# A fused two-layer decoder kernel on 8 cores: the 58 matmuls of constants left out

### What is the reference?

```python
x = x + L0_xattn(layernorm(x), ctx_512, ...)   # self attention + FFN, then cross attention + FFN
x = x + L0_ffn(layernorm(x), ...)              # 8 experts, top 2, gelu, hidden 512
x = x + L1_xattn(layernorm(x), ctx_512, ...)   # cross attention, 16 heads of 8
x = x + L1_ffn(layernorm(x), ...)              # 8 experts, the best one, gelu, hidden 512
return x                                       # x: (16, 56, 128), ctx_512: (16, 1500, 64), float32
```

### Which lines change?

The method `keep_clock` and its ten calls in TensorE's program are left out, 26 + 3 + 2 + 2 + 4 + 2 + 5 + 3 + 9 + 2 = 58 matmuls. The rest of the program of each engine stays as it is.

```diff
-    def keep_clock(self, bank, n):
-
-        some = self.minus_half[:, 0:1].broadcast_to([128, 128])
-        for _ in range(n):
-            self.nc.tensor.matmul(self.ps[:, bank, 0:128], some, some, start=True, stop=True, skip_group_check=True)
...
             pe.wait_ge(vec_ready, 1)
-            K.keep_clock(0, 26)
             pe.wait_ge(consts_loaded, 16)
             ln_xy.pe(pe)
...
             ln_x2.pe(pe)
-            K.keep_clock(6, 3)
             xl0.pe_queries(pe, 0)
...
             xa0_out.pe(pe)
-            K.keep_clock(2, 2)
             bg.pe(pe, 1)
             ln3b.pe(pe)
-            K.keep_clock(2, 2)
             ff2.pe(pe)
             ff2_out.pe(pe)
             bg.pe(pe, 1)
-            K.keep_clock(2, 4)
             ln_m0.pe(pe)
 
             pe.wait_ge(bg.high_done, n_y + 2)
-            K.keep_clock(2, 2)
             moe0.pe(pe)
             xl1.pe_bias(pe)
-            K.keep_clock(1, 5)
             ln_x3.pe(pe)
-            K.keep_clock(1, 3)
             xl1.pe_queries(pe)
...
             xa1_out.pe(pe)
-            K.keep_clock(0, 9)
             ln_m1.pe(pe)
-            K.keep_clock(0, 2)
             moe1.pe(pe)
```

### What does the profiler show before the change?

One profiled execution on the slowest core, in us unless ns is written; L12 is line 12 of the kernel. 1 busy time (PEld: TensorE's weight loads), 2 busy tenths in 40 slices (PEclk: granted clock), 3 DMA queues, 4 the chain that ended last, 5 costly groups with the idle time before them and its releaser, 6 DMA issues.

```text
span 216.6 us, 4181 instructions; the slowest of 8 cores (214.4 to 216.6 us)
## 1 busy us (share of the span) xinstructions
PE 195.3 (90%) x1663; PEld 140.7 (65%) x1663; DVE 114.5 (53%) x252; ACT 115.1 (53%) x275; POOL 53.6 (25%) x51
## 2 busy tenths in 40 slices
PE   8868699978999999999996799996699999989995
PEld 8853555956764544544445689974377777668994
DVE  4268533698857565750114336138897987024422
ACT  2127558616665545646434356542367686880762
POOL 5159436122009997000000140016000000001200
PEclk9999769999999999999999999999999999999999
DMA  6999180000000089994991000059800000000000
GB/s 120 248 317 343 48 257 10 5 0 2 3 0 0 0 185 208 222 199 125 321 327 49 2 0 3 0 174 303 303 0 3 0 3 0 5 3 0 3 0 11
DMA packets 3601, 20.57 MB, mean 95 GB/s; under 512 B 545, under 2 KB 1045, under 8 KB 2431
## 3 DMA queue, kind: packets, MB, share of 16 engines
q1 hardware_dynamic: 3583, 20.32, 33.7%
HBM read 15.65 MB, written 0.06 MB: 73 GB/s over the span
## 4 chain that ended last, share of the span: by engine, by line
PE 72%; DVE 12%; POOL 5%; DMA 4%; ACT 3%; issue 2%; SPq 1%; DVEq 0%; ACTq 0%
PE ps L986 10%; PE ps L647 8%; PE ps L979 7%; PE ps L1252 7%; PE ps L1243 6%; PE ps L1173 6%; PE ps L1187 5%; DVE xa_MX L771 5%; PE ps L980 4%; DMA arena<-in_ctx 4%; PE ps L505 3%; PE ps L225 2%; PE ps L917 2%; PE ps L494 2%; PE ps L117 2%
## 5 line engine op out<-in xcount | busy, mean ns | idle before, releaser
L748 ACT ACTIVATE arena<-ps 125x448 f32<-125x448 f32 x96 | 49.8, 542 | 32.2 <-PE ps L980 22.2
L781 DVE TENSOR_REDUCE xa_MP<-ps 112x1 f32<-112x500 f32 x72 | 45.6, 674 | 15.1 <-PE ps L647 14.5
L183 POOL TENSOR_TENSOR ln_rstd<-ln_var,minus_half 112x1 f32<-112x1 f32 x9 | 5.7, 633 | 108.2 <-DVE ln_var L167 108.2
L1279 ACT ACTIVATE arena<-ps,consts 128x112 f32<-128x112 f32 x64 | 17.2, 359 | 11.8 <-PE ps L1252 11.8
L986 PE MATMUL ps<-arena,ytw 125*64 125x448 f32 x96 | 22.2, 559 | 0.0
L979 PE MATMUL ps<-Q,YH 128*125 128x448 f32 x48 | 20.6, 430 | 0.2 <-ACT arena L748 0.2
L1173 PE MATMUL ps<-Q,KS 128*125 128x224 f32 x96 | 20.0, 298 | 0.3 <-ACT arena L748 0.2
L979 PEld LDWEIGHTS ps<-Q,YH 128*125 128x125 f32 x48 | 8.9, 184 | 15.7 <-ACT arena L748 13.7
L117 PE MATMUL ps<-minus_half 128*128 128x128 f32 x116 | 17.8, 312 | 0.9 <-POOL euler L1507 0.9
L1173 PEld LDWEIGHTS ps<-Q,KS 128*125 128x125 f32 x96 | 15.0, 186 | 4.7 <-ACT arena L748 3.0
L117 PEld LDWEIGHTS ps<-minus_half 128*128 128x128 f32 x116 | 16.9, 228 | 1.5 <-POOL euler L1507 0.9
(11 more groups left out here) (168 smaller groups left out, 294.0 us busy)
## 6 DMA issues: line engine op xcount, KB each, us to landing
W<-in_w SPq DMA_DIRECT2D x4, 2048.0 KB
KS<-W SPq DMA_DIRECT2D x12, 375.0 KB, 6.7
V<-in_fold SPq DMA_DIRECT2D x1, 1280.0 KB, 15.9
arena<-in_a SPq DMA_DIRECT2D x2, 512.0 KB, 11.7
arena<-in_a SPq DMA_DIRECT2D x1, 1024.0 KB, 6.0
arena<-in_a SPq DMA_DIRECT2D x3, 256.0 KB, 8.8
arena<-in_ctxT SPq DMA_DIRECT2D x1, 750.0 KB, 12.2
arena<-in_ctx SPq DMA_DIRECT2D x1, 672.0 KB
```

The source lines that it names most:

```text
L748: nc.scalar.activation(K.PT[:, st % 2, i, :], K.ps[0:TT, self.SCORE_BANKS[n % 2], 0:UC], ACT.Exp, scale=self.scale).then_inc(self.exp_done, 1)
L781: nc.vector.tensor_reduce(K.xa_MP[0:BR, i:i + 1], K.ps[0:BR, self.MAX_BANKS[n % len(self.MAX_BANKS)], 0:KC], axis=AX.X, op=ALU.max).then_i ...
```

### How fast was the old version?

| what | before |
|---|---|
| time, median of 3 runs | 220.62 us (218.88 to 220.65) |
| the profiled execution's own time | 218.68 us |
| its span, slowest core (all cores) | 216.6 us (214.4 to 216.6) |
| mean granted TensorE clock by core | 0.976 to 0.992 |
| TensorE matmuls busy | 195.3 us (90%), 1663 records |
| VectorE, ScalarE, GpSimd busy | 53%, 53%, 25% |
| chain that ended last | TensorE 72%, VectorE 12%, GpSimd 5%, DMA 4% |
| constant matmuls (L117) | 116 records, 17.8 us busy |

### What was predicted before the run?

The prediction took TensorE to set most of the end, with 72% of the span in the chain that ended last. It summed 220.6 + 4.5 - 0.7 = 224.4 and predicted 224.2 us, range 218.5 to 229.0.

### Did it help?

The edit cost 2.2% of the run time.

The kernel without the 58 constant matmuls takes 224.75 us, the median of 4 runs (224.30 to 225.46), against 220.61 us (218.88 to 220.65), also of 4. The ratio is 1.0219, with a 95% interval of 1.0179 to 1.026: slower by 2.2%.

The account below looks back on a forecast made before the run.

Parts of the forecast that it names:

- The last gap: Before the last expert stage: without constants TensorE is busy some 0.65 of 3 us; clock falls, chance 0.6, costing 2.0 us.
- The gap at 143 to 147 us: Near the maxima of the second cross attention: clock falls, chance 0.8, half hidden under maxima, costing 1.3 us.
- The gap at 124 us: Around the first expert stage: TensorE less idle than at the other gaps; clock falls, chance 0.35, costing 1.2 us.
- The start: Through the first projections, scores and values: 2.3 and 2 us gained against 3 lost, much hidden; counted as 0.
- 2.3 us of earlier transposes: First layer norm: its output is ready at 7.43 us, its transpose starts behind the constants at 9.74; that delay goes.
- 3 us of low clock: Projections, scores and values of 9.7 to 21 us: about 6 us of matmuls run at the low level, +3 us.
- 2 us of a dip that goes: Low clock until about 31 us in the kernel before: later real work may fill this dip, worth -2 us.
- Time freed in the later gaps, 0.7 us: Places after the start: the next operand comes as the constants end; 0.7 us gained for all of them together.
- The strongest way to a faster kernel: Later gaps too short to lose the clock, start gains 2.3 and 2 us: about 217 us; faster by over 1%, chance 0.12.

### Why was the prediction right in its sum, and where its terms were off?

The kernel became slower because TensorE's clock falls from 2.4 to 1.2 GHz in the gaps around the layer norms, and comes back only after real work has run for some microseconds at half the pace. Behind the last gap the same 16 matmuls took 3.73 us at a granted clock of 0.50 instead of 2.02 at 1.00. With the 11 constants ahead of the last expert stage put back alone the clock stayed at 1.00 through that gap, the 16 took 2.02 us again and the kernel took 221.3 us instead of 224.75; with the 21 of the seven middle places back alone it took 222.2 us; with only the 26 at the start left out it took 220.15 us, as before (220.6).

The forecast was 224.2 us, against 224.75 measured. Its own sum came to 224.4, and would be 224.5 with 0.8 times half of 3.4 us as 1.4 and not 1.3; no reason is given for the 0.2 us less. That the sum came so close is in part luck: its terms were off by up to 0.7 us in both directions, and what they measured adds up to 5.1 us in the profiled executions, 4.1 by the medians. Step by step, in means over the cores of one execution of each kernel:

- **The last gap.** The forecast saw that real work fills some 0.65 of 3 us there, less than in a stretch of the kernel before that had lost the clock, and gave a fall a chance of 0.6 and a price of 3.4 us: 2.0 us. The busy share was 0.70 of 3.00 us. The fall came on all eight cores, and it cost 2.33 us on average. The chance was too low and, for the mean of the cores, the price too high; between the slowest cores, which make the time, the stage grew by 3.0 us. The clock stayed low for 6.8 us on four cores, whose last stage took about 20.5 us, and for 3.4 us on the other four, whose stage took about 19.0 us, against 17.4 before. A low stretch cost nearly half its length, 3.1 and 1.6 us.
- **The gap at 143 to 147 us.** Priced at 1.3 us, with half of it hidden under VectorE's maxima. It fell on all eight cores and the stretch to the values of the second cross attention grew by 0.70 us only. The price of a fall was about right: the four cores of the kernel before that kept the clock took 19.6 us for the stretch, the changed kernel's 20.8 to 21.0, so 1.2 us more. But the other four cores of the kernel before had already lost the clock near there, two at 146 to 150 and two at 151 to 158 us, and took 20.2 and 21.2 us, so there was less to lose. The forecast had no term for that.
- **The gap at 124 us.** Priced at 1.2 us, from a chance of 0.35, the least likely of the three. The stretch ahead of the first expert stage grew by 0.73 us and the stage itself by 0.99, 1.7 together. Five cores entered the stage with the clock falling and took 16.5 us for it instead of 14.94. The other three lost the clock before the stage and had it back by then; two of those, low from 117 to 127 us, needed 14.1 to 14.2 us to reach the stage instead of 12.1. Every core had the low clock on the way to the stage or in it, so the chance was too low and the term undersized.
- **The start.** Counted as 0, from 2.3 us of earlier transposes, 3 us of low clock and 2 us of a dip that goes. Zero is what came, within the spread: the first queries started 0.3 us later on average, where kernels with one and the same start differ by 0.7, and the kernel before stood at 40.37 us and the one that lacks only the 26 constants at 40.22. The parts were read from one core. The earlier transposes are 1.45 us on average over the cores (7.40 against 8.85), and the dip at 24 to 31 us existed in that execution on that one core alone; five others had one between 14 and 21 us, two none before 40 us. On those five the constants kept the clock for the projections but not for the scores, which took 2.8 to 3.3 us with the constants too. The lag of the low clock was there: the slowest cores began their next block of work at 21.19 instead of 18.21 us, and both came to the output projection of self attention at 28.0 us, one of them through its own dip.
- **Time freed in the later gaps, 0.7 us.** Not seen where it can be read, at the last gap; in the others it cannot be told from the low clock. The stretch from the values of the second cross attention to the last stage grew by 0.12 us instead, and the operand that TensorE waits for came no earlier: the constants had stood in time that was idle anyway.

The strongest way to a faster kernel was that the later gaps are too short to lose the clock and that the start gains 2.3 us and 2 us of a dip. It failed in both halves: the clock fell on all eight cores at the last gap and at the one before the second cross attention, on five at 124 us, and the start gained nothing.

The Trainium skill, page "TensorE: Matmul & The Clock Gate", in Part 1, says that the clock is gated to 1.2 GHz when TensorE has been idle and goes to 2.4 GHz after sustained work, and that the point at which it rises differs from run to run of the same kernel. The trace agrees with the first: the same matmuls took 3.73 and 2.02 us, though the clock fell here without a full stop, with TensorE busy 0.70 of 3.00 us. To the second it shows the like between cores: eight with the same program had low stretches of 3.4 or 6.8 us behind the same gap. The same page of the Trainium skill, in "HAM oscillation — how this bites in real kernels", charges half of a low stretch as lost time; measured here were 3.1 of 6.8 and 1.6 of 3.4 us.

### What carries over to other kernels?

Constant matmuls in a gap of TensorE are worth their place where a long TensorE-bound stage stands right behind the gap: with only the 11 of the 58 that stand ahead of the last expert stage the kernel was 0.6% slower than with all of them, without any it was 2.2% slower. At the start, where the stages wait for DMA, VectorE or GpSimd, they brought nothing (220.15 us without the 26 there), and held the first transposes back by 1.45 us. Between these two lies the gap ahead of the second cross attention, where TensorE waits for VectorE in part: a fall of 6.8 us there still cost 1.2 us. One way to size a gap is to compare what TensorE would do in it without the fillers with a stretch of the same trace that lost the clock, then to price the fall at half of the low time in which TensorE sets the pace, and to look at all cores, since one core's dips are not the others'.

### What was not expected of the hardware?

At the start the granted clock read 1.00 while the pace was half. That holds for the kernel before as well, whose first 16 records of constants took 3.00 us beside a 1.00, where 30 later took 3.70. In the changed kernel's slowest core no low clock is recorded before 115 us, though 8 projections took 2.05 us (1.12 in the kernel before, behind the constants) and 16 scores 3.26 us (1.74). Two stretches of it show the column:

```profile
14.00:16.00 2.00, 0.81 (x6) 0.63 (x8) 1.01 (x2) 0.00 (x0) 2.00 (x1) 1.00 1.06 248
16.00:18.00 2.00, 2.00 (x14) 1.29 (x10) 0.98 (x2) 0.00 (x0) 2.00 (x2) 1.00 1.08 298
```

The trace's first entry on the clock of this core stands at 20.4 us, and where there is none the column shows 1.00. So ahead of the first change of level that the trace records, the durations of the matmuls tell the clock, and the column does not.

The fall is also not tied to one place: in the kernel before, with all constants, two cores had low stretches at 151 to 158 us and two at 146 to 150, in the maxima of the second cross attention, where no constants stand between the matmuls; the falls at 146 us come behind 1.9 us of waiting for VectorE. Why these gaps and not others lose the clock on a given core was not tried.
